# Off-mask statistics of four row tiles in the last stage, and another order of the first lists

## What was changed

The off-mask statistics of lower tiles 0 to 3 (r = 0, 2, 4, 6) leave the first stage; the last stage loads their rows again, in halves, and finds the minima and sums there; the diagonal sums of chunk 0 go to DRAM in between and their rows are finished in step 13 of the last stage. The first twelve PSUM banks are copied out by ScalarE instead of VectorE. The first lists of all engines are reordered: the graph rows' copies and the mask tiles come ahead of the first row sum, blocks 0 and 1 are split in halves, and loads are reordered.

```diff
-EXP_ORDER = (0, 2, 4, 6, 8, 10, 12, 15, 14, 16, 18, 20, 22, 24, 26, 28, 30)
+EXP_ORDER = (8, 10, 12, 15, 14, 16, 18, 20, 22, 24, 26, 28, 30)
+FIRST_READ = 12
+LATE = CT
...
 # SyncE, load_row(r)
                 if r % 2 == 0 and r >= 4:
-                    sp.wait_ge(exp_done, EXP_ORDER.index(r - 4) + 1)
+                    if t - 2 < LATE:
+                        sp.wait_ge(rowsum_done, r - 3)
+                        sp.wait_ge(rowsum_upper, 1)
+                    else:
+                        sp.wait_ge(exp_done, EXP_ORDER.index(r - 4) + 1)
...
-            load_raw(0); load_row(1); load_raw(1); load_raw(2); load_row(2); load_raw(3); load_row(3); load_x(1)
-            load_raw(4)
-            load_raw(5); load_raw(6); load_row(4); load_raw(7); load_row(5); load_raw(8); load_raw(9)
+            load_raw(0); load_row(1); load_raw(1); load_raw(2); load_row(2); load_raw(3); load_raw(4); load_row(3)
+            load_raw(5); load_raw(6); load_x(1); load_raw(7); load_row(4); load_raw(8); load_row(5); load_raw(9)
...
 # SyncE, last stage
+                load_low(0, 0)
+                load_low(0, 1)
+                sp.dma_start(xlow[:, :, :], tiles_of(x1_d, 0)).then_inc(lowsum_loaded, 16)
+                sp.dma_start(olow[:, :, :], tiles_of(o_d, 0)).then_inc(lowsum_loaded, 16)
                 for p in range(HT - 2):
...
+                    if p and p % 3 == 0 and p // 3 < LATE:
+                        load_low(p // 3, 0)
+                        load_low(p // 3, 1)
...
 # GpSimd
-            split(1); scaled(1)
+            split(1, FIRST); scaled(1); split(1, SECOND)
             split(3); degree(2); scaled(2); degree(3); scaled(3)
-            split(5); feature_scales(1)
-            split(7); degree(4); scaled(4); degree(5)
+            split(5)
+            split(7); feature_scales(1); degree(4); scaled(4); degree(5)
...
 # ScalarE
+            def gather_first(v, j0, j1):
+                sc, qi = SWEEP[v][1:3]
+                for j in range(j0, j1):
+                    if j == 7:
+                        act.wait_ge(sweep_done, v + 1)
+                    else:
+                        act.wait_ge(unit_done, unit_count(v, j))
+                    lo = CW * sc + QW * (j // 2)
+                    act.activation(aggT[:, j % 2, lo:lo + QW], ps[j][:, :], ACT.Copy).then_inc(first_read, 1)
...
-            rowsum(0); graph_rows()
-            split(0, FIRST); split(0, SECOND); scaled(0); rowsum(1); scaled(1)
-            split(2); exp_row(0); rowsum(2); scaled(2); rowsum(3)
-            split(4); scaled(3)
-            split(6); exp_row(2); rowsum(4); rowsum(5); scaled(4)
-            split(8); scaled(5); rowsum(6)
-            split(10); scaled(6); exp_row(4); rowsum(7)
-            split(12); scaled(7); exp_row(6); rowsum(8)
+            graph_rows(); rowsum(0)
+            split(0, FIRST); scaled(0); split(0, SECOND); rowsum(1); scaled(1)
+            split(2); gather_first(1, 0, 8); rowsum(2); scaled(2)
+            split(4); gather_first(3, 0, 4); rowsum(3); scaled(3)
+            split(6); rowsum(4); scaled(4)
+            split(8); rowsum(5); scaled(5); rowsum(6)
+            split(10); scaled(6); rowsum(7)
+            split(12); scaled(7); rowsum(8)
...
+            def low_exp(i, h):
+                act.wait_ge(nb_done, len(EXP_ORDER) + i + 1)
+                part = lowrow[:, HALF * h:HALF * h + HALF]
+                act.activation(part, part, ACT.Exp, bias=nboff[:, col(i)], scale=-OFF,
+                               accum_out=zlow[:, col(i)] if h else zz[:, 1, col(i)]).then_inc(exp_done, 1)
...
                     for q in range(4):
                         turned(p, q)
...
+                        if p and p % 3 == 0 and p // 3 <= LATE and q % 2 == 0:
+                            low_exp(p // 3 - 1, q // 2)
...
 # VectorE
-            moments(0); upper_sum(0); graphs(); fast_flag()
-            split(0, FIRST, 1); upper_sum(1); split(0, SECOND, 2); least_first(0); least_second(0)
-            split(1)
-            split(2); gather(1, 0, 8)
-            split(3); least_first(2); gather(3, 0, 3)
-            split(4); gather(3, 3, 8); least_second(2); moments(1)
+            moments(0); graphs(); fast_flag(); upper_sum(0)
+            split(0, FIRST, 1); split(0, SECOND, 2); upper_sum(1)
+            split(1, FIRST, 1); split(1, SECOND, 2)
+            split(2)
+            split(3)
+            split(4); gather(3, 4, 8)
             split(5)
             split(6); gather(5, 0, 8)
-            split(7); least_first(4); gather(7, 0, 3); least_second(4); gather(7, 3, 8)
-            split(8)
-            split(9); least_first(6)
+            split(7); moments(1)
+            split(8); gather(7, 0, 8)
+            split(9)
             split(10)
-            split(11); least_second(6)
+            split(11)
...
+            def low_least(i, h):
+                dve.wait_ge(low_loaded[h], 16 * (i + 1))
+                half = lowrow[:, HALF * h:HALF * h + HALF]
...
+                    dve.tensor_reduce(mn[:, col(i)], half, AX_X, ALU.min)
...
+                    dve.tensor_reduce(mnb[:, col(i)], half, AX_X, ALU.min).then_inc(mn_done, 1)
...
                 for p in range(HT - 2):
                     for q in range(4):
                         if q == 3:
                             turned(p, q)
                         score_bank(p + 1, q)
                         if q < 3:
                             turned(p, q)
...
+                        if q == 2 and p % 3 and p // 3 < LATE:
+                            low_least(p // 3, p % 3 - 1)
+                        if q == 0 and p == 3 * LATE:
+                            row_greatest(slice(0, LATE), nb_done, len(EXP_ORDER) + LATE, nm_link, HCH, nm_done)
+                        if q == 2 and p == HT - 3:
+                            low_finish()
```

More of the change, by code:

```diff
@@ L66 @@
 SUPERS = 2 * (len(GS) - 1)
-ACC_END = 8 * SUPERS + 2 * NQ
+FIRST_READ = 12
+ACC_ALL = 8 * SUPERS - FIRST_READ
+ACC_END = ACC_ALL + 2 * NQ
+LATE = CT
 LAST_USE = {SWEEP[v][0]: v for v in range(TAIL)}
@@ L75, in hi_rank @@
 def hi_rank(w):
-    return sum(hi_on_pool(i) == hi_on_pool(w) for i in range(w + 1)) + (not hi_on_pool(w))
+    return sum(hi_on_pool(i) == hi_on_pool(w) for i in range(w + 1)) + 1
 def raw_count(w):
@@ L120, in gnn_kernel @@
         mnb = sb("mnb", [P, TILES], F32)
+        zlow = sb("zlow", [P, LATE], F32)
         deg = sb("deg", [P, TILES], F32)
@@ L226, in gnn_kernel @@
         Og = sb("Og", [P, D], F32, regX)
+        lowrow = sb("lowrow", [P, N], F32, regX)
+        xlow = sb("xlow", [P, LATE, D], F32, regX + 4 * N)
+        olow = sb("olow", [P, LATE, D], F32, regH + 4 * CT * D)
         ps = [ctx.enter_context(nc.psum_tensor(f"ps{i}", [P, QW], F32)) for i in range(BANKS)]
         x1_d = nc.dram_tensor("x1_scratch", (N, D), F32, kind="Internal").ap()
+        o_d = nc.dram_tensor("o_scratch", (LATE * P, D), F32, kind="Internal").ap()
         qh_d = nc.dram_tensor("qh_scratch", (P, KD, N), F32, kind="Internal").ap()
@@ L278, in gnn_kernel @@
         unit_done = sem("unit_done")
+        first_read = sem("first_read")
         acc_done = sem("acc_done")
@@ L343, in gnn_kernel @@
         off_loaded = [sem(f"off_loaded{i}") for i in range(2)]
+        low_loaded = [sem(f"low_loaded{i}") for i in range(2)]
+        lowsum_loaded = sem("lowsum_loaded")
+        low_out = sem("low_out")
+        low_stored = sem("low_stored")
         offmn_done = sem("offmn_done")
@@ L396, in wait_lo @@
         def wait_lo(e, w):
-            e.wait_ge(lo_dve, w + 2)
+            e.wait_ge(lo_dve, w + 3)
         def ring_plan(fast):
@@ L503, in _ @@
             load_x(0); load_row(0)
-            load_raw(0); load_row(1); load_raw(1); load_raw(2); load_row(2); load_raw(3); load_row(3); load_x(1)
-            load_raw(4)
-            load_raw(5); load_raw(6); load_row(4); load_raw(7); load_row(5); load_raw(8); load_raw(9)
-            load_row(6)
-            load_biases(); load_raw(10); load_raw(11); load_row(7); load_x(2); load_raw(12); load_raw(13)
+            load_raw(0); load_row(1); load_raw(1); load_raw(2); load_row(2); load_raw(3); load_raw(4); load_row(3)
+            load_raw(5); load_raw(6); load_x(1); load_raw(7); load_row(4); load_raw(8); load_row(5); load_raw(9)
+            load_row(6); load_raw(10); load_row(7); load_raw(11)
+            load_biases(); load_raw(12); load_x(2); load_raw(13)
             load_row(8); load_raw(14); load_row(9)
@@ L542, in residual_rows @@
                         sp.dma_start(xc[c % 2][:, :, :], tiles_of(x, CT * (c + 2))).then_inc(x_loaded[c % 2], 16)
-                    if not fast or c >= HCH:
+                    if not fast or c >= HCH or c == 0:
                         sp.dma_start(tiles_of(x1_d, CT * c), x1[c % 3][:, :, :]).then_inc(x1_stored[c % 3], 16)
@@ L559, in chunks @@
                         sp.wait_ge(ring_free, ring[("O", c - 1, 1)] + 1)
```

(120 more changed lines are left out.)

## What the kernel has to compute

```python
# x (4096, 256), adj (4096, 4096), sparse with a full diagonal
h = relu(layernorm(x))
deg = adj.sum(axis=1); dis = (deg + 1e-8) ** -0.5
x = x + (dis[:, None] * adj * dis[None, :]) @ h @ W.T + b
h = relu(layernorm(x))
graph_id = searchsorted(ptr, arange(4096), side='right') - 1     # ptr[i] = 64 i, 33 entries
mask = graph_id[:, None] == graph_id[None, :]
a = where(mask, (h @ Wq.T + bq) @ (h @ Wk.T + bk).T / 16, 0)
scores = (a + adj + adj) * where(mask, 1.0, -1e6)
out = x + (softmax(scores) * mask) @ (h @ Wv.T + bv)
```

## The kernel as it stood

| | |
|---|---|
| device time, median of 3 runs | 711.02 us (709.71 to 711.38) |
| profiled execution: own time, span | 711.44 us, 709.6 us |
| busy: TensorE, VectorE, ScalarE, GpSimd | 95%, 82%, 62%, 39% |
| mean granted clock of TensorE | 0.987 |
| DMA moved | 186.48 MB |

### Its profile

How to read it: one execution, slowest core, us unless ns; L and a number is a source line. 1 busy time by engine, 2 the same in 40 slices (tenths; PEclk the granted TensorE clock), 3 DMA queues, 4 the chain that set the end, 5 groups by cost and what they waited for, 6 DMA issues and landing times.

```text
span 709.6 us, 10088 instructions
## 1 busy us (share of the span) xinstructions
PE 672.7 (95%) x3733; PEld 579.2 (82%) x3733; DVE 585.2 (82%) x977; ACT 437.6 (62%) x492; POOL 276.8 (39%) x382
## 2 busy tenths in 40 slices
PE   1798699999999999999999999989999999999997
PEld 0577588788888888888888999988988988988987
DVE  4999997999999999899997678867677676676674
ACT  4768787867796877968620466646455545445543
POOL 5548463666557446475350565560000000000000
PEclk9999899999999999999999999999999999999999
DMA  8999999999999999999741122343465555565520
GB/s 320 425 421 413 411 416 385 364 406 349 416 417 411 391 420 373 410 426 379 244 147 35 41 75 91 110 157 105 178 218 183 193 183 171 181 208 160 175 82 18
DMA packets 43150, 186.48 MB, mean 263 GB/s; under 512 B 3895, under 2 KB 23512, under 8 KB 27608
## 3 DMA queue, kind: packets, MB, share of 16 engines
q1 hardware_dynamic: 43096, 185.78, 68.4%
HBM read 179.47 MB, written 6.29 MB: 262 GB/s over the span
## 4 chain that ended last, share of the span: by engine, by line
PE 80%; DVE 11%; DMA 4%; issue 2%; ACT 1%; POOL 1%; SPq 0%; DVEq 0%; POOLq 0%; ACTq 0%
PE ps L421 25%; PE ps L422 24%; PE ps L423 24%; PE ps L1789 4%; DVE alo L1075 3%; DMA row<-in_adj_dram 2%; DMA raw<-in_adjT_dram 2%; DVE aggT L1160 1%; DVE mn L1131 1%; DVE aggT L1162 1%; DVE mnb L1136 1%; DVE Wlo L1178 1%; PE ps L1660 1%; PE ps L1698 1%; ACT row L825 1%
## 5 line engine op out<-in xcount | busy, mean ns | idle before, releaser
L421 PE MATMUL ps<-ahi,Ghi 128*128 128x512 f32 x512 | 203.2, 397 | 26.4 <-POOL Glo L688 15.0
L422 PE MATMUL ps<-alo,Ghi 128*128 128x512 f32 x512 | 202.0, 395 | 0.0
L423 PE MATMUL ps<-ahi,Glo 128*128 128x512 f32 x512 | 201.7, 394 | 0.0
L1075 DVE TENSOR_TENSOR alo<-raw,ahi 128x2048 fp32r<-128x2048 f32 (+1 forms) x65 | 162.2, 2524 | 5.5 <-ACT ahi L840 3.5
L421 PEld LDWEIGHTS ps<-ahi,Ghi 128*128 128x128 f32 x512 | 97.9, 191 | 49.3 <-POOL Glo L688 15.1
L825 ACT ACTIVATE row<-row 128x4096 f32<-128x4096 f32 (+1 forms) x32 | 112.3, 3512 | 8.2 <-DMA row<-in_adj_dram 8.2
L423 PEld LDWEIGHTS ps<-ahi,Glo 128*128 128x128 f32 x512 | 97.8, 191 | 20.9
L422 PEld LDWEIGHTS ps<-alo,Ghi 128*128 128x128 f32 x512 | 97.9, 191 | 20.0
L696 POOL CAST ahi<-raw 128x2048 fp32r<-128x2048 f32 x32 | 69.9, 2185 | 54.2 <-PE ps L423 47.8
L840 ACT ACTIVATE ahi<-raw 128x2048 fp32r<-128x2048 f32 (+1 forms) x33 | 61.2, 1858 | 31.8 <-PE ps L423 28.5
L832 ACT ACTIVATE row<-row,nboff 128x4096 f32<-128x4096 f32 (+1 forms) x17 | 61.6, 3623 | 26.1 <-DVE nboff L1138 23.1
(11 more groups left out here) (165 smaller groups left out, 1309.2 us busy)
## 6 DMA issues: line engine op xcount, KB each, us to landing
row<-in_adj_dram SPq DMA_DIRECT2D x30, 2048.0 KB, 11.7
raw<-in_adjT_dram SPq DMA_DIRECT2D x56, 1024.0 KB, 8.9
adjr<-in_adj_dram SPq DMA_DIRECT2D x16, 1024.0 KB, 5.6
offr<-in_adj_dram SPq DMA_DIRECT2D x15, 1024.0 KB, 5.1
raw<-in_adjT_dram SPq DMA_DIRECT2D x16, 512.0 KB, 7.2
xg<-in_x_dram SPq DMA_DIRECT2D x16, 256.0 KB, 7.6
row<-in_adj_dram SPq DMA_DIRECT2D x4, 1024.0 KB, 11.6
xa<-in_x_dram SPq DMA_DIRECT2D x4, 512.0 KB, 4.0
```

The costliest lines, as they stand in the source:

```text
L421: e.matmul(o, lh, rh, start=first, stop=False)
L422: e.matmul(o, lh, rl, start=False, stop=False)
L423: return e.matmul(o, ll, rh, start=False, stop=last)
L1075: dve.tensor_tensor(alo[w % RAWS][:, part], raw[w % RAWS][:, part], ahi[w % RING_A][:, part].bitcast(F32), ALU.subtract).then_inc(lo_dve, 1)
```

## A guess before measuring

The prediction took TensorE to bound the kernel nearly everywhere except at its beginning, where VectorE's list sets the pace. It summed 711 - 7 (beginning) + 1 (last stage) = 705 us, range 699.5 to 709.5.

## Timing with the edit

The edit cost 1.8% of the run time.

The changed kernel takes 723.57 us (median of 4 runs, 722.14 to 725.84) against 710.71 us for the kernel before, timed beside it (4 runs, 709.71 to 711.38): a ratio of 1.0185, 95% interval 1.0152 to 1.0218. It is 12.9 us slower; the forecast was about 6 us faster. The profiled execution took 722.44 us with a span of 720.6 us, 11.0 us longer than the span before. Busy time hardly differs: TensorE 677.2 us against 672.7, VectorE 573.2 against 585.2.

A forecast was written before the change was run, and what follows sets the result against it.

The forecast's parts named there:

- The step that failed: Last stage: the added reductions and exponentials mostly fit the slack and cost 1 us in all.
- busy shares: Last stage: of 100 us TensorE is busy 100.00, VectorE 69.47, ScalarE 51.31, so an extra 2.3 us reduction per step mostly fits.
- The forecast's sum: Whole kernel: 711 - 7 + 1 = 705 us, from the beginning's net gain and the last stage's charge.
- this very place: Last stage: the extra reduction stands ahead of the transposed quarter's split and the next row's greatest score; 1 us charged in all.
- The strongest case that it set against itself: Last stage: eight reduction steps and four exponential steps each stall TensorE about 0.8 us (10 us); 714 us; slower given 0.08.
- The second step that failed: Beginning: moved work and new order save net 7 us, kept afterwards since TensorE then runs without gaps.
- The first sweep: Beginning: the first sweep was expected about 3 us earlier.
- the work left VectorE: Beginning: four rows' minima (18.3 us) and twelve bank copies (8.2 us) come off VectorE.
- the copies took 0.6 us each on ScalarE: Beginning: ScalarE gets the twelve bank copies, at perhaps 0.6 us each.
- The cost forecast at row 3: Beginning: ScalarE's row 3 sum stands behind copies waiting for TensorE, GpSimd's block 5 behind that row's tile; some 2 us lost.
- about 6 (9.7 - 6 + 2): Beginning: about 6 us of TensorE's 9.7 us of later waits go, and some 2 us come back.
- VectorE's list set the pace of the beginning alone: Beginning: VectorE has hardly a gap in the first 110 us, so its list sets the pace; DMA queues are full.

## Review

### Why the prediction was wrong

The main cause of the slower kernel is the order of instructions in the last stage, not the amount of work added there. That stage got 12.2 us longer (220.8 against 208.6 us in the profiled executions), while everything ahead of it came out 1.2 us shorter. With the same work in another order there, and nothing else changed, the kernel took 704.7 us instead of 715.8 (both with the repair of the first stage that is told below) and the stage 210.0 us instead of 221.1.

**The step that failed: the last stage was charged 1 us in all.** The forecast read the slack from busy shares (VectorE 69.47 us of 100, ScalarE 51.31) and set one reduction of 2.3 us against a step of about 13 us. The share was a fair guide to whether the work fits: with the reductions behind the next row's greatest score and the new loads behind the next upper tile, TensorE is busy 100.00 us of 100 in that window with VectorE at 78.78 us, and the stage takes 1.4 us more than before the change. But the changed kernel has the work in two places without slack:

- *The loads.* 3 MB of new loads were issued ahead of the upper tile that step 1 needs. It landed 15.8 us after its issue, TensorE waited 4.07 us and then ran some matmuls at half their pace; step 1 took 19.65 us instead of 13.08. With the loads behind the tile it took 14.6 us, with the reductions moved as well 13.04 us. The forecast's sum has no term for these loads and for what is queued ahead of what. With them issued behind the tile, and the first-stage repair below in both kernels, the kernel took 709.9 us instead of 715.8: 5.9 us. The Trainium skill, page "DMA: Bandwidth & Descriptors", section "Queues, rings and completion order", says that on each DMA engine "descriptors are consumed in ring order". The trace agrees: xlow and olow (the residual and the diagonal sums of the four row tiles) and the tile, issued in this order at 503.30, 503.96 and 504.53 us, landed 12.9, 13.9 and 15.8 us later, so in the same order; ahead of the new loads the tile needed at most 10.1 us.
- *The reductions.* They stood between a quarter's split and the last quarter's split, on VectorE's way to the greatest score that ScalarE's next exponential needs. Each of seven later steps grew by about 0.7 us, 5.1 us in all. Moved behind the greatest score, where VectorE otherwise waits for TensorE, they cost nearly nothing: the kernel took 710.3 us instead of 715.8 (the first-stage repair in both), 5.5 us less. The forecast named this very place and still charged next to nothing for it. The strongest case that it set against itself, 714 us, priced each step with a reduction or with new exponentials at 0.8 us: the steps with a reduction came near that, the four with exponentials grew by 0.1 us each, and that case too left the loads out.

Both edits together gave 11.1 us, set against the 12.2 us by which the stage had grown.

**The second step that failed: 7 us net from the first stage.** Some pieces were forecast well. The first sweep began 4.2 us earlier (forecast 3), the work left VectorE, and the copies took 0.6 us each on ScalarE, as estimated. The cost forecast at row 3, whose sum on ScalarE now stands behind bank copies and ahead of GpSimd's block 5, came too, but mis-sized: GpSimd waited 6.6 us for that sum and TensorE 6.7 us for block 5's low half, where 2 us were charged. The waits of TensorE behind its first one (three of them in the kernel before, where the forecast counted two) grew from 9.7 to 14.8 us instead of shrinking to about 6 (9.7 - 6 + 2), and the stage ended 0.9 us later. The step that the forecast lacked is the place of a small group of instructions: the changed list has the moments of feature rows 4 to 7 (the mean and variance that the feature scales need) behind three more splits and eight bank sums that wait for TensorE, where they came ahead of all these before. They were done at 67.9 us. GpSimd's scales waited for them, ScalarE waited 13.4 us for GpSimd with row 5's sum behind that wait, and the next row's load waited for this sum, so that SyncE issued nothing for 28.7 us and the DMA engines, full in the kernel before, idled half the time from 60 to 80 us. The group is 1.8 us of work. With it ahead of block 5's split, where VectorE was idle, and nothing else changed, the first stage ended 9.1 us earlier (387.9 against 397.0 us) and the kernel took 715.8 us instead of 723.6.

With this repair the first stage ends 8.2 us ahead of the kernel before, near the 7 us that were forecast (6.7 to 8.2 us in the four kernels with the repair), but in part by luck, as it does not come the way that the forecast gave. The first sweep begins 3.4 us earlier, and the later waits up to 110 us are 8.4 us, only 1.3 us less than before. The rest goes with TensorE's granted clock: its mean from 40 to 100 us is 0.94 instead of 0.91, and from 370 to 380 us 1.00 instead of 0.83, an estimated 60 x 0.03 + 10 x 0.17 = 3.5 us for which the forecast had no term. Nor did VectorE's list set the pace of the beginning alone, as the forecast had it: with the minima and the copies taken off it, VectorE waits 24.0 us for high parts of blocks up to 110 us, while the DMA engines are full from 40 to 100 us (share 1.00). What sets the pace there instead was not tried.

With all three repairs the kernel takes 704.7 us, 1.0% (0.5 to 1.6%) less than before: near the 705 us that were forecast for a change that, as made, takes 723.6 us. That nearness does not bear the forecast's sum out, since it rests on three other places of the same work.

What stays open: the middle stage of the profiled executions is 2.1 us shorter after the change, from the last aggregation matmul to the first exponential of the last stage. The runs of the experiments, which do not differ there, show both about 103 and about 104.5 us, so that no cause is claimed. Nor was it tried to take away block 5's wait of 6.7 us.

### What to carry to other kernels

A busy share says whether work fits into a stage, not whether it fits where it is put: on an engine that runs its list in order, place extra work directly ahead of a wait that the engine has anyway, and behind everything that another engine will need next. Before new loads go into a queue, look at which older load will stand behind them and when it is needed. When a list is reordered, follow every producer in it that feeds a chain over several engines, however short it is: 1.8 us of moments moved down a list cost 9.1 us of the first stage.

### What the runs showed of the hardware

- The instruction that issues a load can itself be held up: the upper tile's issue, behind 5 MB of loads issued in the 3.3 us before it, occupied SyncE's queue for 6.63 us, where its median is 0.45 us. In all four kernels with this order it took 6.50 to 6.89 us, in the three with the tile ahead of the new loads at most 0.49 us.
- After TensorE's wait of 4.07 us in step 1 of the last stage, twelve matmuls started 0.21 us apart instead of 0.11 us, at half the pace. The mean granted clock of 515 to 530 us was 0.89 in the changed kernel, 1.00 in the kernel before.
- The runs of one program can spread more than the 0.7% effect of an edit: with only the new loads moved, four runs took 718.09 to 725.86 us, the two shorter ones at a mean granted clock of 0.988 and 0.990, the two longer ones at 0.979 and 0.981. The lengths of the stages, and twelve runs of each edit beside the moved moments, show the effects that four whole times did not.
